# A fused two-layer transformer kernel on eight cores: both layers hand on by halves, semaphores count beats, all engine orders rewritten

## What was changed

- Both layers' beats are cut: projections, squares, sums, rotations and their transposes by bank (q or k); scores' maxima, exponentials, transposes and products with v by parity of the head; output projection, layer norm and its transposes by tile; gate, gelu, product and down projection by chunk of units.
- For the second tile's scores, each half of the queries (64) takes its 128 keys in one product, instead of three products of 64 keys for all queries. The mask and the half of the mixed values that is swapped follow.
- One semaphore for each engine and slot counts finished beats; a wait names a beat, and its place in that engine's order gives the count.
- The order of every engine is written out beat by beat, all of it new, the second block included.
- Moved work: the sigmoid of the fast-weight gate is exp, add, reciprocal and two products instead of tanh and two fused passes, by half; the squares of the first q go to another buffer; the residual of layer 0 is turned from token-major xn instead of multiplied from xT; GpSimd's subtraction for x_lo in the hidden layer and in front of the experts goes to VectorE, with one of ScalarE's two passes; ScalarE's table set is changed only where a beat needs another; the epsilon is added inside ScalarE's and VectorE's formulas; q's and k's first weights are loaded apart, k first; 7 warm-up products instead of 10.

```diff
+        beats_done = {engine: [sem(f"{NAMES[engine]}_{letter}_beats_done") for letter in LETTERS] for engine in TURNS}
+        def done(engine, s):
+            return beats_done[engine][s], 1
+        def after(engine, s, name, *at):
+            return beats_done[engine][s], PLACES[engine][(s, name, *at)]
...
# SyncE
-            load("wqk0", wqkv0[:, 0:2 * INNER], w["wqkv"][0][:, 0:2 * INNER])
+            load("wk0", wqkv0[:, INNER:2 * INNER], w["wqkv"][0][:, INNER:2 * INNER])
             sp.dma_start(x0[:, TILES:2 * TILES], xv[1]).then_inc(x_loaded[1], 16)
+            load("wq0", wqkv0[:, 0:INNER], w["wqkv"][0][:, 0:INNER])
+            load("wv0", wqkv0[:, 2 * INNER:], w["wqkv"][0][:, 2 * INNER:])
             load("fast", fast[:], w["fast"])
-            load("wv0", wqkv0[:, 2 * INNER:], w["wqkv"][0][:, 2 * INNER:])
...
# ScalarE
-                if name == "turn":
-                    act.wait_ge(gs["qkT_done"][s], unit(a, t))
-                    nc.scalar.copy(qkT[:, s, :, tok(t)], bank[:, 2 * t:2 * t + 2, :].rearrange("p a (b n) -> p (a b) n", n=P)
+                if name == "tq":
+                    act.wait_ge(*after("PE", s, "turn_s", a, t, k))
+                    nc.scalar.copy(qkT[:, s, 4 * k:4 * k + 4, tok(t)], bank[:, 2 * t + k, :].rearrange("p (b n) -> p b n", n=P)
...
+                if name == "pc":
+                    act.wait_ge(*after("PE", s, "turn_p", a, t, k))
+                    nc.scalar.copy(bufC[:, j, heads_of(k)].rearrange("p h n -> p (h n)"), bank[:, 2 * t + k, :]).then_inc(*ready)
...
-                    for i in range(2):
-                        nc.scalar.activation(th[:, s, i, :], bank[:, 1 + i, 0:S], ACT.Tanh, scale=0.5).then_inc(g["th_ready"], 1)
+                    nc.scalar.activation(th[:, s, a, :], bank[:, 3, 0:S], ACT.Exp, scale=-1.0).then_inc(*ready)
...
# VectorE
+                if name == "red":
+                    dve.wait_ge(*after("Activation", s, "sq", a, t, k))
...
+                    link(nc.vector.tensor_reduce(qk_n[:, j, heads_of(k)], squares, AX_X, ALU.add))
+                    nc.vector.tensor_scalar(qk_n[:, j, heads_of(k)], qk_n[:, j, heads_of(k)], 1e-24, None, ALU.max).then_inc(*ready)
...
+                    link(nc.vector.tensor_scalar(th[:, s, a], th[:, s, a], 1.0, None, ALU.add))
+                    link(after_wait(nc.vector.reciprocal, th[:, s, a], th[:, s, a]))
+                    link(vt(th[:, s, a], th[:, s, a], bank[:, 3, 0:S], ALU.mult))
+                    vt(th[:, s, a], th[:, s, a], bank[:, 3, S:2 * S], ALU.mult).then_inc(*ready)
...
+                if name == "lnm":
+                    dve.wait_ge(*after("PE", s, "ln", a, t))
+                    moments(s, [j], lambda u: bank[:, 1 + t, 0:P])
+                if name == "nrm":
+                    dve.wait_ge(*after("Activation", s, "lnr", a, t))
+                    normalise(s, [j], lambda u: bank[:, 1 + t, 0:P], xn)
+                if name == "lo":
...
+                    link(nc.vector.tensor_scalar(hnT[:, s, tok(t)], bank[:, 1 + t, P:2 * P], ln_g[:, a:a + 1], ln_b[:, a:a + 1], ALU.mult, ALU.add))
+                    vt(x_lo[:, s, AT + t * P:AT + (t + 1) * P], hnT[:, s, tok(t)], x_hi[:, s, AT + t * P:AT + (t + 1) * P].bitcast(F32), ALU.subtract
...
# TensorE
-            for _ in range(10):
+            for _ in range(7):
                 mm(ps[0][:, 3, 0:P], ident[:], ident[:])
...
-                            for h in range(2):
-                                mm(o[h][:, c:c + 64], q[h][:, P:2 * P], kk[h][:, P:P + 64], start=False, stop=False)
-                            for h in range(2):
-                                mm(o[h][0:64, c + 64:c + P], q[h][:, P:P + 64], kk[h][:, 64:P], start=False, stop=end)
-                            for h in range(2):
-                                last = mm(o[h][64:128, c + 64:c + P], q[h][:, P + 64:2 * P], kk[h][:, P + 64:2 * P], start=False, stop=end)
+                            for half in range(2):
+                                for h in range(2):
+                                    last = mm(o[h][64 * half:64 * half + 64, c], q[h][:, P + 64 * half:P + 64 * half + 64],
+                                              kk[h][:, 64 + 64 * half:64 + 64 * half + P], start=False, stop=end)
...
-                    mm(stream(s), ident[:], xT[:, s], stop=False)
-                    pe.wait_ge(gs["oT_ready"][s], unit(a, 1))
+                    if a == 0:
+                        turn_onto(stream(s, t), xn[:, j], start=(t == 0), stop=False, shared=True)
+                    else:
+                        pe.wait_ge(*after("DVE", s, "x2t", 0))
+                        mm(stream(s, t), ident[:], xT[:, s, tok(t)], start=(t == 0), stop=False, shared=True)
                     for i in range(4):
-                        last = mm(stream(s), wo[:, a, i, :], oT[:, s, i, :], start=False, stop=(i == 3))
-                    last.then_inc(gs["mlp_product"][s], 1)
+                        last = mm(stream(s, t), wo[:, a, i, :], oT[:, s, i, tok(t)], start=False, stop=(i == 3), shared=True)
+                    last.then_inc(*ready)
...
+                    for half in (1, 0):
+                        out, units = hidden(half)
+                        mm(out, w1_hi[:, a, units], x_hi[:, s, AT:], start=(half == 1), stop=False, shared=True)
+                        mm(out, w1_lo[:, a, units], x_hi[:, s, AT:], start=False, stop=False, shared=True)
+                    pe.wait_ge(*after_all("DVE", s, ("lo", a, 0), ("lo", a, 1)))
+                    for half in (1, 0):
+                        out, units = hidden(half)
+                        last = mm(out, w1_hi[:, a, units], x_lo[:, s, AT:], start=False, shared=True)
+                    last.then_inc(*ready)
```

More of the change, by code:

```diff
@@ L45 @@
                   a_wq=P, a_wk=P, a_wv=P, a_wo=P)
[L48 to L55, removed]
@@ L59 @@
[L59 to L69, removed]
@@ L71 @@
[L71 to L83, removed]
@@ L85 @@
[L85 to L89 removed]
+A, B_, W = 0, 1, 2
@@ L90, with places @@
 }
 def beats(turns):
-    rest = {strand: iter(todo) for strand, (_, todo) in STRANDS.items()}
-    order = [(STRANDS[strand][0], *next(rest[strand])) for strand in turns]
-    assert len(order) == sum(len(todo) for _, todo in STRANDS.values())
-    return order
+    order = []
+    for beat in turns.split():
+        s, name, *at = beat.split(".")
+        order.append((LETTERS.index(s), name, *map(int, at)))
+    assert len(order) == len(set(order))
+    return order
+def places(engine):
+    count, place = [0] * len(LETTERS), {}
+    for beat in beats(TURNS[engine]):
+        count[beat[0]] += 1
+        place[beat] = count[beat[0]]
+    return place
@@ L101, in build @@
+PLACES = {engine: places(engine) for engine in TURNS}
+NAMES = {"PE": "pe", "DVE": "dve", "Activation": "act", "Pool": "pool"}
 def build(nc, x_d, out_d, w):
@@ L267, in build @@
[L267 to L273, removed]
@@ L305, in build, with shifted, heads_of, chunk @@
+        def shifted(t):
+            return slice(t * P + 1, (t + 1) * P + 1)
+        def heads_of(k):
+            return slice(HEADS * k, HEADS * (k + 1))
+        def chunk(s, c, half):
+            n = CH[c][1]
+            return ps[s][0:n, 1 + c, S * (1 - half):S * (2 - half)]
         block = ctx.enter_context(nc.Block())
@@ L371, in _ @@
                     nc.gpsimd.tensor_copy(bandb[:].rearrange("p t n -> p (t n)"), table["band"]).then_inc(band_ready, 1)
[L372 to L380, removed]
             def split_weight(hi, lo, weight):
-                nc.gpsimd.tensor_tensor(lo, weight, hi.bitcast(F32), ALU.subtract).then_inc(weights_split, 1)
+                nc.gpsimd.tensor_tensor(lo, weight, hi.bitcast(F32), ALU.subtract).then_inc(*done("Pool", W))
             nc.gpsimd.dma_start(w1_hi[:], w["w1"]).then_inc(loaded["w1_hi"], 16)
@@ L469, in beat @@
[L469 to L478 removed]
+                ready = done("Activation", s)
@@ new lines, in beat @@
+                if name in ("rsx", "rsy"):
+                    use(LN_EXP)
+                    act.wait_ge(*after("DVE", s, "momx" if name == "rsx" else "momy"))
+                    rsqrt(s, rstd[:, js], meanvar[:, js, 1], bias=eps[:], exp_bias=0.0)
+                if name == "hx":
+                    act.wait_ge(*after("PE", s, "turn_x"))
+                    nc.scalar.copy(hT[0:64, s, 0:S], bank[0:64, 3, 0:S]).then_inc(*ready)
+                if name == "xt":
+                    act.wait_ge(*after("DVE", s, "hxb"))
+                    nc.scalar.copy(xT[:, s, :], bank[:, 3, 0:S]).then_inc(*ready)
@@ new lines, in beat @@
+                if name == "fw_rs":
+                    use(LN_EXP)
+                    act.wait_ge(*after("DVE", B_, "fw_norm"))
+                    rsqrt(s, fw_r[:], fw_n[:], scale=LN_SCALE, exp_bias=ln_root[:])
+                if name == "fw_turn":
+                    act.wait_ge(*after("PE", s, "fw_turn"))
+                    nc.scalar.copy(q0T[:, s, :], bank[:, 3, 0:S]).then_inc(*ready)
```

(152 more changed lines are left out.)

866 lines of the change are left out of this document (430 added, 436 removed).

## What the kernel has to compute

```python
xn = layernorm(x)
x = x + fast_weights(xn) + local_net(xn)      # block 0
xn = layernorm(x)
x = x + (window + compressed + top64 attention)(xn) + experts(xn)   # block 1

# local_net, twice; 8 heads of 64, window 64
h = shift_token(x)                             # second half of the channels is one token late
q, k, v = split(h @ wqkv)
q, k = l2norm(q) * q_scale, l2norm(k) * k_scale
q, k = rotary_xpos(q, k)
x = x + local_attention(q, k, v) @ wo          # each query sees itself and the 64 keys before it
h = layernorm(shift_token(x)) * ln_g + ln_b
a, g = split(h @ w1 + b1)                      # 341 units each
x = x + (a * gelu(g)) @ w2 + b2
```

## Baseline

| | before |
|---|---|
| median of 3 runs | 209.22 us (208.51 to 209.74) |
| span of the profiled execution, slowest core | 207.3 us (cores 203.9 to 207.3) |
| TensorE (PE) busy | 181.6 us, 88% of the span |
| weight loads (PEld) | 152.2 us, 73% |
| VectorE (DVE) busy | 143.2 us, 69% |
| ScalarE (ACT) busy | 121.0 us, 58% |
| GpSimd (POOL) busy | 64.5 us, 31% |
| chain that ended last | PE 67%, DVE 13%, ACT 11%, DMA 4%, issue 3% |

### Its profile

One profiled execution on the slowest core, in us unless ns is written; L12 is line 12 of the kernel. 1 busy time (PEld: TensorE's weight loads), 2 busy tenths in 40 slices (PEclk: granted clock), 3 DMA queues, 4 the chain that ended last, 5 costly groups with the idle time before them and its releaser, 6 DMA issues.

```text
span 207.3 us, 4222 instructions; the slowest of 8 cores (203.9 to 207.3 us)
## 1 busy us (share of the span) xinstructions
PE 181.6 (88%) x1564; PEld 152.2 (73%) x1564; DVE 143.2 (69%) x439; ACT 121.0 (58%) x277; POOL 64.5 (31%) x74
## 2 busy tenths in 40 slices
PE   2769579987899988899998878898999999999994
PEld 2624465674778766767876676777999999999993
DVE  2289985866487864679786345669589999937522
ACT  2244853863687656687552974448655573587840
POOL 0266543260560512100435692101031007650000
PEclk9999996999999999999999889999999999999999
DMA  5999990020009001000020004600000000000001
GB/s 96 288 308 317 327 312 31 5 49 0 0 3 370 39 20 32 0 3 0 5 51 0 5 0 149 259 0 5 0 2 0 3 0 2 3 0 3 0 0 51
DMA packets 5394, 14.19 MB, mean 68 GB/s; under 512 B 461, under 2 KB 3327, under 8 KB 4991
## 3 DMA queue, kind: packets, MB, share of 16 engines
q1 hardware_dynamic: 4511, 7.66, 12.3%
q0 software_dynamic: 576, 5.68, 7.9%
q10 hardware_dynamic: 288, 0.59, 1.1%
HBM read 12.60 MB, written 0.26 MB: 62 GB/s over the span
## 4 chain that ended last, share of the span: by engine, by line
PE 67%; DVE 13%; ACT 11%; DMA 4%; issue 3%; SPq 0%; POOL 0%; DVEq 0%; ACTq 0%
PE ps L909 56%; PE ps L916 6%; PE ps L912 4%; DMA x<-x 4%; ACT qkT L507 2%; DVE ge L796 2%; DVE newt L646 1%; ACT bufA L494 1%; ACT bufB L512 1%; DVE bufB L627 1%; ACT bufC L524 1%; DVE qk_n L742 1%; DVE stats L654 1%; DVE xn L668 1%; DVE hT L784 1%
## 5 line engine op out<-in xcount | busy, mean ns | idle before, releaser
L380 POOL TENSOR_TENSOR bufA<-bufB,tab_sin 128x512 f32<-128x512 f32 x16 | 24.7, 1553 | 46.4 <-DVE qk_n L743 23.5
L587 ACT ACTIVATE qkT<-ps,small 128x256 f32<-128x256 f32 x64 | 25.7, 474 | 9.4 <-PE ps L909 9.3
L909 PE MATMUL ps<-m_w,qkT 128*128 128x128 f32 x256 | 30.9, 276 | 0.0
L909 PEld LDWEIGHTS ps<-m_w,qkT 128*128 128x128 f32 x256 | 29.7, 192 | 0.2
L909 PE MATMUL ps<-x_hi,m_w_hi 128*128 128x256 f32 x64 | 20.2, 316 | 0.0
L909 PE MATMUL ps<-x_hi,m_w_lo 128*128 128x256 f32 x64 | 17.9, 280 | 0.0
L909 PE MATMUL ps<-x_lo,m_w_hi 128*128 128x256 f32 x64 | 17.9, 280 | 0.0
L858 DVE SCALAR_TENSOR_TENSOR fast<-ps,comb,fast 128x128 f32<-128x128 f32 x32 | 9.6, 344 | 10.7 <-PE ps L909 10.5
L912 PE MATMUL ps<-ident,bufB 128*128 128x128 f32 x104 | 15.1, 278 | 1.4 <-DVE bufB L627 1.4
L909 PEld LDWEIGHTS ps<-qkT 64*128 64x128 f32 (+1 forms) x256 | 12.3, 162 | 5.3 <-issue 3.4
L766 DVE TENSOR_REDUCE ssq<-ps 128x8 f32<-128x1024 f32 x8 | 9.7, 1217 | 8.6 <-PE ps L909 8.6
(11 more groups left out here) (203 smaller groups left out, 434.9 us busy)
## 6 DMA issues: line engine op xcount, KB each, us to landing
m_w_hi<-in_m_w POOLq DMA_DIRECT2D x1, 2048.0 KB, 17.1
m_w<-in_m_w SPq DMA_DIRECT2D x1, 2048.0 KB, 8.2
m_w<-in_m_w POOLq DMA_DIRECT2D x1, 2048.0 KB, 8.7
vmix<-v SPq DMA_DIRECT2D x8, 130.0 KB, 2.3
m_w<-in_wqkv SPq DMA_DIRECT2D x1, 768.0 KB, 21.5
wqkv_hi<-in_wqkv POOLq DMA_DIRECT2D x1, 768.0 KB, 10.7
m_w<-in_w SPq DMA_DIRECT2D x1, 684.0 KB, 13.2
w_hi<-in_w POOLq DMA_DIRECT2D x1, 684.0 KB, 9.5
```

The lines of the kernel that those rows point to most:

```text
L380: return nc.gpsimd.tensor_tensor(bufA[:, j, hs].rearrange("p h (a n) -> p h a n", a=2), halves[:, :, ::-1], tab, ALU.mult)
L587: last = nc.scalar.activation(hbuf[:, s, a % 2, 2 * t + i, :], bank[:, 1 - t, S * i:S * (i + 1)], ACT.Relu, bias=m_b1[:, a, 2 * t + i:2 * ...
L909: return nc.tensor.matmul(out, a, b, start=start, stop=stop, skip_group_check=shared)
```

## On the chip

The edit cost 7.0% of the run time.

The changed kernel takes 224.12 us (median of 4 runs, 223.06 to 228.39) against 209.06 us before: the ratio is 1.0699, 95% interval 1.0644 to 1.0754. It is 15 us slower, where 4.5 us less were forecast.

The account below looks back on a forecast made before the run. TensorE was taken to bound the kernel. Gains of 3 (layers), 2 (start), 1 (bridge) and 1 us (scores), less 2.5 us given back, made 4.5 us off 209.2: 204.7 us, range 200 to 210.

Parts of the forecast that it names:

- the idle time that new hand-overs could win: TensorE's idle time: 10.5 us at the start, 8.4 in the layers, 3.9 up to 150 us, 2.9 at the end.
- The term given back: Splits' fixed cost (156 ns a ScalarE pass), doubled norm steps and the gate's reciprocal form on VectorE: 2.5 us lost.
- Finer hand-overs win idle time: Halved passes feed TensorE 0.43 us sooner: 3 of the layers' 8.4 us idle; start loads and passes by bank, 2 us.
- the bridge: Stretch from the layers' end at 120 us up to 150 us, TensorE idle 3.9 us; 1 us to be won.
- The second block: Expert and second-attention stage from 150 us on, TensorE busy 54.38 of 57.30 us; the change leaves it almost alone.
- The scores' products: Second tile's scores: 64 of 256 products (61 ns each) fall away, those left are wider; 1 us won.
- The strongest way to the other side: VectorE's added passes at start and layer norms end last in each layer, finer orders stall queues: 212 us; slower 0.22.

## Afterwards

### Why the prediction was wrong

**The main cause.** VectorE became the engine that the two layers wait for. The change put 35.0 us more on it (178.2 us busy against 143.2), and in the stretch from 30 to 120 us it is busy 82.9 of 90 us where it was 61.9, while TensorE's idle time there rose from 8.4 to 19.8 us. Taking VectorE's excess away, with the order of TensorE's work left as it is, gave 9.1 of the 15 us back: with the gate's sigmoid on ScalarE alone the kernel took 218.8 us instead of 224.1, with GpSimd's weight splits held back alone 219.9 us, and with both and the subtraction for the hidden layer's low part back on GpSimd 215.1 us. Each pass taken off also shortens the chain of linked passes that it stands in; the runs do not separate a full queue from a longer chain.

**What bounds the kernel.** The prediction took TensorE as the bound and counted the idle time that new hand-overs could win, 25.7 us. The reading was right for the kernel before. The step that failed was to keep that bound for the kernel after: from 30 to 120 us TensorE had 8.4 us to spare and VectorE 28.1, and the change adds work only to the second. A budget of VectorE's new passes against those 28.1 us was the sum to make; up to the end of the layers they came, lengthening included, to 27.4 us (127.9 us busy against 100.5).

**The term given back, 2.5 us.** This is where that failing shows in the sum: the term was to cover the splits' fixed cost, doubled norm steps and the gate's new form, and it was guessed and not added up from passes. Three things were in it or should have been. First the gate: the kernel before had two fused passes of 0.42 us for a half; the new form has an add, a reciprocal and two products, and a reciprocal over 256 columns took 1753 ns, 4.2 times a product's 421 ns. That is 8.5 us more of VectorE, and taking 8.1 of them away was worth 5.3 us. Second, the subtraction that forms x_lo, the low part of the hidden layer's and the experts' input, moved to VectorE: 6.4 us, never counted; giving back the hidden layer's 5.6 us of them alone changed nothing (224.3 us). Third, VectorE's passes grew longer beside GpSimd's, of which the prediction says nothing: 15.4 us of lengthening under splits and sine products against 3.3 us before. The new orders put the weight splits between the rotations, beside VectorE's small passes; holding them back was worth 4.2 us with all work kept.

**Finer hand-overs win idle time: 3 us in the layers, 2 at the start, 1 in the bridge.** ScalarE's copies did get shorter as forecast, 587 ns for half instead of 1012, and TensorE's wait for them fell from 3.0 to 2.1 us. But the first consumer's gain turned into a wait for VectorE's cosine products (6.4 us, a wait that the kernel before did not have). At the start nothing was won: 10.5 us idle before 30 us in both, and the first weights, now loaded apart, are themselves waited for, 3.8 us.

**The second block, left "almost alone apart from its order".** This failed too. From the last gated product of the layers to the end the kernel before takes 60.3 us and the changed one 67.0, though TensorE is idle for only 3.0 us of it in both. The old order ran 51 more of TensorE's products beside the layers, where they filled idle time; the new one leaves them for the end. The stretch stayed at 67 to 68 us whatever was taken off VectorE.

**The scores' products, 1 us.** They fell from 256 to 192 and from 15.6 to 9.8 us busy, 5.8 us, more than forecast. What that was worth in time was not measured; TensorE as a whole was busy 3.2 us longer, at a granted clock of 0.95 from 30 to 120 us where it was 0.97.

**The strongest way to the other side** named the right mechanism, VectorE's added passes as the wait that ends last in each layer, and gave it 212 us. The time was 224.1, because it was priced as a stall here and there and not as a queue that is full for 90 us.

**Where the hand-overs and orders stand.** They are not the main cause, but they are not free either. With VectorE relieved by the three edits and all work kept the kernel is still 3% slower (215.05 us), and its layers end at 146.2 us, as early as before (147.0): what is left of the loss shows as the 6.8 us that the stretch behind them is longer. With the refinement step behind each reciprocal root (three small VectorE passes each) left out as well, the kernel fell by 10.4 us to 204.6, while the kernel before fell by 1.5 us to 207.8 with the same step left out. So VectorE still held the layers, and relieving it further outweighs those 6.8 us, but it does not remove them (66.9 us against 60.2). Whether an order that starts the second block's products earlier would win them back at full work was not run.

### What to carry to other kernels

Before cutting passes into halves to feed the busiest engine sooner, write down for every other engine what the cut, the new forms and the moved work add to it in each stage, and hold that against its spare time in that stage: here VectorE had 28 us to spare from 30 to 120 us, was given 27 us more up to the end of the layers, and became the limit. Look up the duration of every new operation at its own size; the gate's reciprocal and add cost 5.3 of the 15 us. When an order is rewritten, count what the bound engine has left to do behind each stage: 51 products that no longer ran beside the layers came back as 6.7 us at the end. Keep long GpSimd passes away from stretches in which VectorE runs chains of small passes out of SBUF, since each of these can last as long as the GpSimd pass beside it.

### What the runs showed of the hardware

Small VectorE passes were stretched beside GpSimd's up to sevenfold: the one that writes q_factor took 171 to 1220 ns in the changed kernel, and 170 to 172 ns with the weight splits held back. Not all passes are hit. The two lines below are of the changed kernel; both run among GpSimd's rotations and splits, and the reduction keeps its time while the pass behind it on 8 numbers a lane takes up to 1185 ns.

```profile
L761 DVE TENSOR_SCALAR qk_n<-qk_n x16: 171/172/1185, 14.3 to 109.1; 128x8 f32<-128x8 f32 x16
L760 DVE TENSOR_REDUCE qk_n<-bufA x12: 670/676/687, 13.6 to 102.2; 128x8 f32<-128x512 f32 x12
```

The Trainium skill, page "SBUF — State Buffer", section "Who interferes with whom", states that VectorE and GpSimd share one pair of SBUF ports as an exclusive lock for a whole instruction. By it VectorE contends when an instruction has two SBUF inputs and GpSimd's reads SBUF, or in a two-port mode, which tensor_scalar can enter, and never with tensor_reduce on trn2. This trace agrees, with 1185 ns for the tensor_scalar and 687 ns at most for the reduction.

ScalarE took the gate's work at little cost: two more passes for each of the four halves while VectorE lost 8.1 us, and the kernel was 5.3 us faster, although ScalarE was then busy 129.4 us instead of 127.0. It had the room that VectorE lacked.
